# Fewer zero matmuls behind the first scores of a cross-attention and expert kernel

## The chip, the cores and the metric

One Trainium2 chip, eight cores, one program on all of them. Each core takes 2 of the 16 sequences; nothing is exchanged between cores. The metric is the device time of the slowest core in microseconds (us). The chip's cores form two dies, 0 to 3 and 4 to 7.

## The reference

For each sequence of 256 tokens with 256 features (cut to what matters):

```
h   = mha(ln(x), ln(x), ln(x), Wq1, Wk1, Wv1, Wo1, causal=True)     # 16 heads of 16
x   = x + mha(h, ctx, ctx, Wq2, Wk2, Wv2, Wo2, causal=False)
s   = ln(x) @ W_gate + b_gate;  the two best of 8 experts by s
x   = x + sum over the two of s_e * (relu(ln(x) @ W1_e + b1_e) @ W2_e + b2_e)
mha: softmax(q k^T / 4) v @ Wo + bo,   q = xq Wq + bq, and so on
```

All of it in float32. The zero matmuls that the change is about compute nothing of this.

## The kernel before

Every product of full precision is made of three passes over numbers split into a high and a low part (names with HI and LO). TensorE (PE) does the projections, the scores and the expert products; ScalarE (ACT) takes the high part and the exponentials; VectorE (DVE) takes the low part and the row maxima; GpSimd (POOL) takes low parts of weights and the causal mask; SyncE (SP) issues the loads and the copies that stack queries and keys.

The order on all engines is set by one clock of *ticks*, written by hand. `S_AT` says in which tick a score is made, `T_AT` in which tick its transposed form is made for the exponential, `JOBS_AT` in which tick another product ("job") is made, `VALUES_AT` the products with the values. In each tick PE does the score, then the transposed form, then the values, then the jobs, and at the end as many zero matmuls as `WARM_AFTER` has for the tick (lines 1008 to 1025):

```
for tick in TICKS:
    ...
    keep_warm(WARM_AFTER.get(tick, 0))      # L1025
```

`keep_warm(count)` (L798) issues `count` matmuls of 128x512 on a tile of zeros into `o_bank`, which nobody reads at that time. It waits for nothing. A program of this kind is in order on each engine, so what stands behind a zero matmul on PE waits until that has been issued.

The scores of a first unit (sequence 0, first attention) are numbered 0 to 15; 0 to 7 are in ticks 0 to 7, tick 8 has no score, 8 to 15 are in ticks 9 to 16. A score is two matmuls of 128x256 (L973) into one of two banks, `s_bank`. So score g waits until DVE has taken the maximum of score g-2 (`max_done`, g-1). The maximum is two custom instructions, L641 and L644, each with a short one that reads the result out. In tick 3 PE also makes job v1 number 1 (12 matmuls, L810).

On DVE the same ticks bring the low parts of the queries (L734, after ACT's L578), the values (L699), the low part of a weight in tick 9 (L607) and, later, the low parts of the context's keys (`k2`, L734). In tick 9, job `mt` 0 turns the maxima of scores 0 to 7 (L953); ACT copies them (L541) and issues a DMA of its own (L507, `maxima`) that puts them beside the queries. The first transposed form (L986, tick 13) waits for that DMA. Between, in ticks 10 and 11, PE makes `k2` 0 and 1 (L818, six matmuls each).

Of the kernel before, what the change touches and what calls it, by code (L numbers as in the profile page):

```python
# [76 lines left out]
T_START = (13, 22, 30, 41, 58, 66, 75, 84)  # L77
BOTH_HALVES = (0, 1)
WARM_UP = 27
WARM_AFTER = {-19: 6, -3: 8, 3: 4, 4: 8, 5: 5, 6: 3}  # L80
S_AT = {start + i: 8 * m + i for m, start in enumerate(S_START) for i in range(HALF)}
T_AT = {start + i: 8 * m + i for m, start in enumerate(T_START) for i in range(HALF)}

# [88 lines left out]
def build(nc, x, ctxT, watt, w12, wg, bcol, brow, b2, const, out):  # L172
    ctx = ExitStack()
    with ctx:
# [618 lines left out]
        def _(pe):  # L793
# [4 lines left out]
            def keep_warm(count):  # L798
                for _ in range(count):
                    nc.tensor.matmul(o_bank[:], zeros[:, 0:P], zeros, start=True, stop=True)  # L800
# [210 lines left out]
            for tick in TICKS:  # L1011
# [11 lines left out]
                for each in jobs_at(tick):  # L1023
                    job(*each)
                keep_warm(WARM_AFTER.get(tick, 0))  # L1025

# [52 lines left out]
```

How the kernel before makes its waits and increments, by code:

```python
        def queries_wait(engine, u, f, p):  # L292
            f = 0 if u in BOTH_HALVES else f
            moved = [v for v in range(u + 1) if f == 0 or v not in BOTH_HALVES]
            engine.wait_ge(filled_q[f][p], DMA_INC * len(moved))
# [5 lines left out]
        def keys_stacked(engine, u):  # L302
            engine.wait_ge(filled_k, KEY_DMAS * DMA_INC * (u + 1))
# [1 line left out]
        def weights_split(engine, n):  # L305
            on_pool = n in POOL_SPLITS
            engine.wait_ge(w_lo_pool if on_pool else w_lo, sum((k in POOL_SPLITS) == on_pool for k in range(n + 1)))
# [24 lines left out]
            def fill_keys(u):  # L332
                q = u % B
                sp.wait_ge(minus_set[q], 2)
                if u >= B:
                    sp.wait_ge(st_done, H * (q + 1))
                name = "k1" if u < B else "k2"
                for r in range(OFFSET):
                    if r == 0:
                        sp.wait_ge(high[name], 2 * (q + 1))
                    elif r == K_LOW:
                        sp.wait_ge(read[name], 2 * (q + 1))
                    for c in range(2):
                        sp.dma_start(stack_k[q][ROWS * c + r:ROWS * (c + 1):BLOCKS, :, c, :].bitcast(F32),
                                     staging_k[ROWS * c:ROWS * (c + 1), r].bitcast(F32)).then_inc(filled_k, DMA_INC)
# [1 line left out]
            def fill_queries(u, f):  # L349
# [5 lines left out]
                        return  # L355
                    halves = slice(0, 2)
                sp.wait_ge(blocks_set, 1)
                sp.wait_ge(read["q1" if u < B else "q2"], 2 * q + f + 1)
```

## Time and profile before

| | |
|---|---|
| median of 3 runs | 167.84 us (167.6 to 168.9) |
| the profiled execution | 168.7 us, span of the slowest core (2) 167.0 us |
| spans of cores 0 to 7 | 164.8, 162.7, 167.0, 164.7, 165.2, 163.1, 165.2, 162.6 us |
| PE, DVE, ACT, POOL busy on core 2 | 93%, 62%, 55%, 45% |
| zero matmuls (L800) | 61 of PE's 1249 matmuls |

Times in rows are us from the start of the core's span. Busy of PE overlaps: the end of one matmul lies behind the start of the next, so the time between starts tells what one costs in a row of them. PEclk is the granted clock of TensorE: 1.00 is 2.4 GHz, 0.50 is 1.2 GHz, its lower level. In brackets behind a row stands how long the engine was idle before it, and what ended that.

### The profile page before, as it was taken

To read this page: it belongs to the slowest core of one execution; us is meant where nothing else is said; L and a number is where in the kernel's file an instruction comes from. 1 tells how busy PE (TensorE), PEld (TensorE's weight loads), DVE (VectorE), ACT (ScalarE), POOL (GpSimd) and SP (SyncE) were. 2 spreads that over 40 slices of the span, in tenths; PEclk is the share of its full clock that TensorE was granted. 3 is DMA by queue.
4 is the path that set the end of the run, shared out by engine and by line. 5 is a ranking of instruction groups with operands and counts; after the bars stand their busy time and mean duration, and the time that the engine had idled before them with its cause. 6 is when DMAs were issued, how large, how long until landed. Compare 5 with 4: busy or idle time off the path is not lost.

```text
span 167.0 us, 3477 instructions; the slowest of 8 cores (162.6 to 167.0 us)
## 1 busy us (share of the span) xinstructions
PE 154.9 (93%) x1249; PEld 133.7 (80%) x1249; DVE 103.3 (62%) x323; ACT 92.5 (55%) x184; POOL 75.0 (45%) x89
## 2 busy tenths in 40 slices
PE   6999999978979999985899999999999999999991
PEld 5778889867667887754867777697999999999990
DVE  0468354899899748992649795411955855652443
ACT  3056152647857898541848775878443344635430
POOL 8568952877997956420300000105361514453410
PEclk9999999999999999999789999999999999999999
DMA  4999998685364727891280000000000000100001
GB/s 88 243 276 283 231 221 246 142 193 154 105 151 148 206 70 186 180 278 56 46 196 15 2 0 6 2 4 0 0 4 0 0 2 4 63 0 4 0 0 63
DMA packets 15708, 16.15 MB, mean 97 GB/s; under 512 B 1515, under 2 KB 14539, under 8 KB 15691
## 3 DMA queue, kind: packets, MB, share of 16 engines
q1 hardware_dynamic: 15611, 15.86, 36.6%
q8 instruction: 10, 0.16, 0.4%
q14 instruction: 7, 0.06, 0.2%
q10 hardware_dynamic: 80, 0.07, 0.1%
HBM read 7.98 MB, written 0.52 MB: 51 GB/s over the span
## 4 chain that ended last, share of the span: by engine, by line
PE 79%; DVE 6%; DMA 4%; ACT 3%; issue 2%; SPq 2%; ACTq 1%; POOL 0%; DVEq 0%; POOLq 0%
PE g_bank L810 23%; PE s_bank L810 11%; PE o_bank L800 10%; PE t_bank L986 8%; PE s_bank L973 7%; PE o_bank L1007 7%; DMA stack_k<-w_down 4%; PE g_bank L818 4%; PE g_bank L928 2%; SPq L346 2%; ACT prob L500 1%; DVE w_down L734 1%; ACT w_down L578 1%; DVE s_bank L644 1%; PE g_bank L880 1%
## 5 line engine op out<-in xcount | busy, mean ns | idle before, releaser
L500 ACT ACTIVATE prob<-t_bank 128x384 f32<-128x384 f32 (+1 forms) x64 | 32.7, 544 | 10.1 <-PE t_bank L986 8.8
L973 PE MATMUL s_bank<-stack_k,stack_q 128*128 128x256 f32 x128 | 28.6, 308 | 2.2 <-DVE mx L644 1.2
L986 PE MATMUL t_bank<-stack_q,stack_k 128*128 128x256 f32 x128 | 26.3, 295 | 3.4 <-ACT prob L500 1.9
L973 PEld LDWEIGHTS s_bank<-stack_k,stack_q 128*128 128x128 f32 x128 | 19.4, 188 | 8.0 <-issue 5.8
L986 PEld LDWEIGHTS t_bank<-stack_q,stack_k 128*128 128x128 f32 x128 | 19.4, 191 | 6.0 <-ACT prob L500 3.4
L477 POOL TENSOR_TENSOR staging_q<-raw_own,staging_q 128x512 fp32r<-128x512 f32 x10 | 13.0, 1296 | 22.8 <-ACT staging_q L561 22.7
L637 DVE TENSOR_REDUCE mx<-s_bank 128x2 f32<-128x512 f32 x32 | 20.7, 685 | 2.9 <-PE s_bank L973 2.4
L800 PE MATMUL o_bank<-staging_q 128*128 128x512 f32 x61 | 17.6, 440 | 1.4 <-POOL staging_q L410 1.4
L810 PE MATMUL g_bank<-act_t,w_up 128*128 128x256 f32 x132 | 17.6, 283 | 0.0
L810 PEld LDWEIGHTS g_bank<-act_t,w_up 128*128 128x128 f32 x132 | 16.3, 188 | 0.7 <-issue 0.4
L406 POOL TENSOR_TENSOR rstd<-rstd,cst 128x2 f32<-128x2 f32 x4 | 3.1, 774 | 28.7 <-DVE rstd L619 26.7
L800 PEld LDWEIGHTS o_bank<-staging_q 128*128 128x128 f32 x61 | 12.6, 216 | 3.9 <-POOL staging_q L410 1.4
L1007 PE MATMUL o_bank<-prob,val 128*32 128x256 f32 (+1 forms) x256 | 15.4, 358 | 0.0
L472 POOL TENSOR_SCALAR_AFFINE_SELECT prob<-prob 128x256 f32<-128x256 f32 x32 | 13.7, 447 | 3.6 <-ACT prob L500 3.1
L644 DVE CUSTOM_DVE_ANT_0 s_bank<-s_bank,cst 128x256 f32<-128x256 f32 x32 | 14.8, 463 | 0.0
L727 DVE SCALAR_TENSOR_TENSOR sums<-g_bank,wexp,sums 128x256 f32<-128x256 f32 x20 | 8.8, 480 | 8.0 <-PE g_bank L810 7.8
L810 PE MATMUL g_bank<-w_down,staging_q 128*128 128x256 f32 x84 | 11.2, 282 | 0.0
L477 POOL TENSOR_TENSOR o_t<-x_in,o_t 128x512 fp32r<-128x512 f32 x5 | 6.4, 1286 | 10.2 <-ACT o_t L561 10.2
L1007 PEld LDWEIGHTS o_bank<-prob,val 128*32 128x32 f32 x256 | 6.7, 109 | 5.0 <-issue 0.2
L641 DVE CUSTOM_DVE_ANT_0 s_bank<-s_bank,cst 128x128 f32<-128x128 f32 x32 | 9.7, 303 | 1.3 <-PE s_bank L973 1.1
L556 ACT ACTIVATE raw_own<-g_bank,bias 128x256 f32<-128x256 f32 x14 | 5.9, 471 | 8.3 <-PE g_bank L810 8.3
L818 PE MATMUL g_bank<-act_t,w_att 128*128 128x256 f32 x72 | 10.3, 287 | 0.1
(146 smaller groups left out, 291.0 us busy)
## 6 DMA issues: line engine op xcount, KB each, us to landing
stack_k<-w_down SPq DMA_DIRECT2D x24, 128.0 KB, 3.5
stack_q<-staging_q SPq DMA_DIRECT2D x8, 256.0 KB, 4.7
sums<-in_w SPq DMA_DIRECT2D x4, 512.0 KB, 5.6
raw_own<-in_w SPq DMA_DIRECT2D x4, 512.0 KB, 4.5
stack_q<-staging_q SPq DMA_DIRECT2D x16, 128.0 KB, 2.7
prob<-in_watt SPq DMA_DIRECT2D x3, 512.0 KB, 8.0
x_in<-in_x SPq DMA_DIRECT2D x2, 256.0 KB, 5.2
prob<-in_ctxT SPq DMA_DIRECT2D x1, 512.0 KB, 10.6
```

The lines of the kernel that those rows point to most:

```text
L472: nc.gpsimd.affine_select(out=diagonal, in_=diagonal, compare_op=ALU.is_ge, fill=0.0, base=0, pattern=[[0, 2], [1, P]], channel_multiplier ...
L477: nc.gpsimd.tensor_tensor(hid[number % HIDDEN][:, LO], relu[number % HIDDEN][:], hid[number % HIDDEN][:, HI], ALU.subtract).then_inc(hid_l ...
L500: nc.scalar.activation(prob[:, h % HALF, low:], t_bank[n % 2][:, low:], ACT.Exp, scale=HD ** -0.5) \
L637: nc.vector.tensor_reduce(mx[q][:, :, col:col + 1], s[:, :].rearrange("p (c k) -> p c k", c=2), AX.X, ALU.max).then_inc(max_done, 1)
L641: nc.vector.tensor_tensor_reduce(out=s[:, 0:P], in0=s[:, 0:P], in1=cst[:, CAUSAL + P:CAUSAL + 2 * P], scale=1.0, scalar=-3e38, op0=ALU.add ...
L644: nc.vector.tensor_tensor_reduce(out=s[:, S:2 * S], in0=s[:, S:2 * S], in1=cst[:, CAUSAL:CAUSAL + 2 * P], scale=1.0, scalar=-3e38, op0=ALU ...
L800: nc.tensor.matmul(o_bank[:], zeros[:, 0:P], zeros, start=True, stop=True)
L810: last = nc.tensor.matmul(g[:, o * D:(o + 1) * D], still[:, a, c, o * P:(o + 1) * P], moving[:, b, c, :], start=(c == 0 and a == b), stop= ...
L818: last = nc.tensor.matmul(g[:, 0:S], weights[:, a, c, o * P:(o + 1) * P], data[:, b, c, :], start=(c == 0 and a == b), stop=(c == C2 - 1 a ...
L973: return nc.tensor.matmul(s_bank[g % 2][:, c * S:(c + 1) * S], stack_q[q][:, at(h), c * P:(c + 1) * P], stack_k[q][:, at(h), h % 2, :], st ...
L986: return nc.tensor.matmul(t_bank[n % 2][:, col:col + S], stack_k[u % B][:, at(h), h % 2, c * P:(c + 1) * P], stack_q[u % B][:, at(h), :], ...
L1007: last = nc.tensor.matmul(o_bank[32 * i:32 * i + 32, lo:base + S], val[q][:, c, h, :], src, start=(c == 0), stop=(c == 1), skip_group_chec ...
```

## The change

The table of zero matmuls has one each in ticks 3 to 8 in place of 4, 8, 5 and 3 in ticks 3 to 6: 6 in place of 20. The entries for ticks -19 and -3 and the 27 at the start stay. No other table, wait or engine is touched.

```diff
-WARM_AFTER = {-19: 6, -3: 8, 3: 4, 4: 8, 5: 5, 6: 3}
+WARM_AFTER = {-19: 6, -3: 8, 3: 1, 4: 1, 5: 1, 6: 1, 7: 1, 8: 1}
```

PE's instructions in the ticks 3 to 10, before. L800 are the zero matmuls, L973 x2 is one score and x4 two, L953 is job `mt` 0 and the L818 behind it is `k2` 0:

```order
L810 MATMUL g_bank<-w_att,act_t 128x256 x12
L800 MATMUL o_bank<-staging_q 128x512 x4
L973 MATMUL s_bank<-stack_k,stack_q 128x256 x2
L800 MATMUL o_bank<-staging_q 128x512 x8
L973 MATMUL s_bank<-stack_k,stack_q 128x256 x2
L800 MATMUL o_bank<-staging_q 128x512 x5
L973 MATMUL s_bank<-stack_k,stack_q 128x256 x2
L800 MATMUL o_bank<-staging_q 128x512 x3
L973 MATMUL s_bank<-stack_k,stack_q 128x256 x4
L953 MATMUL g_bank<-cst,mx 8x128 x2
L973 MATMUL s_bank<-stack_k,stack_q 128x256 x2
L818 MATMUL g_bank<-act_t,w_att 128x256 x6
```

All but the zero matmuls keeps its place between its neighbours. The same place now, from v1 on (L810) to job `mt` 0:

```order
L810 MATMUL g_bank<-w_att,act_t 128x256 x12
L800 MATMUL o_bank<-staging_q 128x512
L973 MATMUL s_bank<-stack_k,stack_q 128x256 x2
L800 MATMUL o_bank<-staging_q 128x512
L973 MATMUL s_bank<-stack_k,stack_q 128x256 x2
L800 MATMUL o_bank<-staging_q 128x512
L973 MATMUL s_bank<-stack_k,stack_q 128x256 x2
L800 MATMUL o_bank<-staging_q 128x512
L973 MATMUL s_bank<-stack_k,stack_q 128x256 x2
L800 MATMUL o_bank<-staging_q 128x512 x2
L973 MATMUL s_bank<-stack_k,stack_q 128x256 x2
L953 MATMUL g_bank<-cst,mx 8x128 x2
```

Scores 4 to 7 now stand one zero matmul behind their forerunner. The last two zero matmuls stand together between scores 7 and 8, since tick 8 has no score; before, nothing stood there. The other engines have the same instructions in the same order.

## Rows read from the trace of the kernel before

**Rows 1.** The page: its head, and PE's granted clock in 40 slices.

```profile
span 167.0 us, 3477 instructions; the slowest of 8 cores (162.6 to 167.0 us)
...
PEclk9999999999999999999789999999999999999999
```

**Rows 2.** The cores: span and mean granted clock.

```profile
core 2: 167.0 us, clock 0.989
...
core 4: 165.2 us, clock 1.000
```

**Rows 3.** Chain of waits, core 2, 26 to 40 us: start, duration, what.

```profile
27.67 0.93 PE o_bank L800 x4
...
28.84 1.84 PE o_bank L800 x8
...
30.91 1.16 PE o_bank L800 x5
...
32.30 0.69 PE o_bank L800 x3
```

**Rows 4.** PE in order of time, core 2: start, duration, instructions.

```profile
32.84 0.86 PE L973 MATMUL s_bank<-stack_k,stack_q 128*128 128x256 f32 x4
34.15 0.38 PE L953 MATMUL g_bank<-cst,mx 128*8 128x128 f32 x2 [0.46 <-DVE mx L644]
```

**Rows 5.** DVE in order of time, core 2.

```profile
28.70 0.48 DVE L734 SCALAR_TENSOR_TENSOR staging_q<-g_bank,bias,staging_q 128x256 fp32r<-128x256 f32 x1 [2.38 <-ACT staging_q L578]
...
30.95 0.46 DVE L644 CUSTOM_DVE_ANT_0 s_bank<-s_bank,cst 128x256 f32<-128x256 f32 x1
...
31.58 0.46 DVE L644 CUSTOM_DVE_ANT_0 s_bank<-s_bank,cst 128x256 f32<-128x256 f32 x1
...
32.34 0.30 DVE L641 CUSTOM_DVE_ANT_0 s_bank<-s_bank,cst 128x128 f32<-128x128 f32 x1 [0.24 <-PE s_bank L973]
...
33.27 0.30 DVE L641 CUSTOM_DVE_ANT_0 s_bank<-s_bank,cst 128x128 f32<-128x128 f32 x1 [0.19 <-PE s_bank L973]
...
33.87 0.33 DVE L641 CUSTOM_DVE_ANT_0 s_bank<-s_bank,cst 128x128 f32<-128x128 f32 x1
...
36.89 0.48 DVE L734 SCALAR_TENSOR_TENSOR w_down<-g_bank,bias,w_down 128x256 fp32r<-128x256 f32 x1 [0.19 <-ACT w_down L578]
```

**Rows 6.** Core 2, a later score in step with DVE: maximum, score, maximum.

```profile
38.48 0.46 DVE L644 CUSTOM_DVE_ANT_0 s_bank<-s_bank,cst 128x256 f32<-128x256 f32 x1
...
39.66 0.30 DVE L641 CUSTOM_DVE_ANT_0 s_bank<-s_bank,cst 128x128 f32<-128x128 f32 x1
```

**Rows 7.** PE in order of time, core 2: that later score.

```profile
39.15 0.47 PE L973 MATMUL s_bank<-stack_k,stack_q 128*128 128x256 f32 x2 [0.16 <-DVE mx L644]
```

**Rows 8.** PE in order of time, core 0: scores 7 and 8.

```profile
34.62 0.86 PE L973 MATMUL s_bank<-stack_k,stack_q 128*128 128x256 f32 x4
```

**Rows 9.** Core 0, DVE: scores 5, 6, 7, 8.

```profile
33.57 0.47 DVE L644 CUSTOM_DVE_ANT_0 s_bank<-s_bank,cst 128x256 f32<-128x256 f32 x1
...
34.13 0.30 DVE L641 CUSTOM_DVE_ANT_0 s_bank<-s_bank,cst 128x128 f32<-128x128 f32 x1
...
35.05 0.30 DVE L641 CUSTOM_DVE_ANT_0 s_bank<-s_bank,cst 128x128 f32<-128x128 f32 x1 [0.18 <-PE s_bank L973]
...
35.65 0.33 DVE L641 CUSTOM_DVE_ANT_0 s_bank<-s_bank,cst 128x128 f32<-128x128 f32 x1
```

**Rows 10.** Stretches of 1 us, core 2: length, busy by engine, PEclk, DMA, GB/s.

```profile
81.00:82.00 1.00, 1.00 (x7) 0.66 0.00 0
82.00:83.00 1.00, 1.00 (x7) 0.50 0.57 110
```

**Rows 11.** PE in order of time, core 2, around the fall of its clock.

```profile
79.86 0.51 PE L986 MATMUL t_bank<-stack_q,stack_k 128*128 128x256 f32 x2 [1.92 <-ACT prob L500]
...
81.27 2.72 PE L810 MATMUL g_bank<-w_att,act_t 128*128 128x256 f32 x12
```

**Rows 12.** PE in order of time, core 6: the same 12 matmuls.

```profile
81.18 1.56 PE L810 MATMUL g_bank<-w_att,act_t 128*128 128x256 f32 x12
```

## The prediction

> **What bounds the kernel now.** I read the page first: core 2 is the slowest, and PE is granted its full clock in nearly all slices [rows 1]. The list of cores then says what core 2 owes to itself: it stands 1.8 us behind core 4, the next [rows 2]. The chain of waits shows that the zero matmuls are on the path: 20 of them in 0.93 + 1.84 + 1.16 + 0.69 = 4.62 us, 0.231 us each [rows 3]. Removing 14 would take 3.2 us off PE. It is not 3.2 us of the kernel, since the scores between them also wait for DVE, two scores back.
>
> The rows of DVE show how much of it is. DVE is idle for 2.38 us until ACT gives it the low part of the queries at 28.70, and the maxima of scores 3 and later stand behind that in program order [rows 5]. ACT's wait is for a DMA, and no zero matmul is ahead of that. So the zero matmuls of tick 3, and most of tick 4's, fill time that PE would wait anyway. From score 4 on DVE has work without a pause but for 0.24 us before score 6 and 0.19 us before score 7 [rows 5]. These 0.43 us are all that DVE can win here: they are what the zero matmuls cost, as DVE sees it.
>
> **The change, part by part.** Scores are numbered as in the ticks.
>
> *With the clock as it is.* Rows of a later score give the shortest round of the pair of banks: the maximum ends at 38.48 + 0.46 = 38.94, PE starts the next score of that bank at 39.15, 0.21 later, and DVE starts on it at 39.66, 0.51 after that [rows 6, 7]. On core 2 the maximum of score 4 ends at 30.95 + 0.46 = 31.41, so score 6 can reach DVE at 31.41 + 0.72 = 32.13; it was 32.34 [rows 5]. The maximum of score 5 ends at 32.04, so score 7 could be there at 32.76 where it was 33.27: 0.51 sooner. Score 6's maximum (32.13 + 0.67 = 32.80, with 0.67 as for score 7, whose maximum starts at 33.27 and ends 0.21 before mt 0's start at 34.15 [rows 4, 5]) lets score 8 come at 33.52, where it was 33.87: 0.35 sooner. Job mt 0 waits for score 7's maximum alone [rows 4], so it, ACT's copy, its DMA and ACT's low part of k2 0, which DVE awaits at 36.89 [rows 5], come 0.5 sooner. DVE's own line gains 0.35. What is late next is this line of DVE's, not PE. Core 2's gain: 0.35 to 0.5 us.
>
> On core 0 ACT gets its data later and DVE is more nearly the bound. Score 5's maximum ends at 33.57 + 0.47 = 34.04, so score 7 can be there at 34.76 and was at 35.05; score 6 is at 34.13, its maximum ends at 34.80, so score 8 can be there at 35.52 and was at 35.65 [rows 8, 9]. Core 0's gain: 0.13 to 0.3 us. The two added zero matmuls behind score 7 take 2 x 0.23 and end before score 8 may start on either core (33.5 - 0.5 = 33.0 on core 2 against 32.25 + 0.24 + 0.46 = 32.95, just so). They are free while the clock is full. The gain ought to be kept: until the expert products PE's work follows these maxima, and behind them PE has nearly no idle time.
>
> *The clock.* What the zero matmuls hid is that PE has little to do here. Now, from the end of v1 at 27.67, where the zero matmuls begin [rows 3], to score 8 at about 33.0 there are 4 scores, 0.24 each (30.91 less 28.84 + 1.84 [rows 3]), and 6 zero matmuls: 2.3 us of issue in 5.3. Score 4 and its zero matmul are done at 28.4, and until score 6 at 31.6 only score 5 and one zero matmul follow, 0.5 us in 3.2. In this execution the clock fell once on core 2, to 0.50, 1.2 GHz, after 81 us [rows 10]; ahead of that PE had been idle for 1.92 us and then had less than 1.4 us to the 12 matmuls of a job [rows 11]. The new stretch has two pauses, of about 1.5 and 1.2 us, with one score and one zero matmul between them; it is emptier over its length than that one.
> The Trainium skill (TensorE: Matmul & The Clock Gate, Part 1: The HAM clock gate) speaks against this change: the lower clock is the default, and it is activity that lifts it. By that rule the clock falls here on most cores and the sum is the first case below; read from the granted clock of before alone, full in these ticks, it would be the second.
>
> The price of a low clock is read from the same 12 matmuls of 128x256: 2.72 us low [rows 11] against 1.56 us full on core 6 [rows 12], so 0.097 us more for each, 0.19 for a score, and, as my estimate by its 512 columns, as much for a zero matmul. If the level is low from score 6 to score 8 on core 0: score 6, a zero matmul, score 7, two zero matmuls are issued in 2 x 0.43 + 3 x 0.42 = 2.1 us from 33.6, so score 8 is issued at 35.7 and reaches DVE some 0.7 later, 36.4 against 35.65: 0.8 us later than before. On core 2 it is 31.6 + 2.1 + 0.7 = 34.4 against 33.87: 0.5 later. If it falls so that it is low behind score 8, the 12 matmuls of k2 0 and 1 take 1.2 us more, of which ACT's issue of the DMA and its copies hide most: k2 0 starts one score behind mt 0, at about 34.6, and its six take half of 1.56, so it is done near 35.4, and DVE had ACT's copy of it at 36.89 only [rows 4, 5, 12]. Lower bound of this term: nothing, all under DVE; upper: 0.8. I take 0.5 lost, less the 0.15 gained on such a core, since where exactly it falls differs from core to core: net +0.3 us on the slowest core.
>
> **Sum.** 168.7 + 0.3 = 169.0 us against the profiled execution. That one is 0.9 above the median of the runs shown, 167.84, so 168.1 us for the median.
>
> **The rivals**, within 1% being 166.2 to 169.5 us, about what a measurement here can tell from no change:
>
> 1. The clock falls somewhere in 31 to 36 us on the slow cores, for one stretch of some 3 us as at 81, and costs about what DVE gains back: -0.2 to +0.8, so 167.6 to 168.7. For it: the emptiness above. Against: core 4 went through the same late ticks in which core 2's clock fell, and has 1.000 in the mean [rows 2]. Chance 0.50, forecast 168.1.
> 2. The clock stays full. Then -0.15 to -0.5 us, 167.3 to 167.7. For it: a zero matmul behind each score may do what eight did. Chance 0.28.
> 3. Slower: the low level stays for a second stretch, through k2, scores 9 to 12 and the first transposed forms. It decides from the point where k2 0, due to end at 35.4 on core 2, starts low and k2 1 does too. The 12 matmuls of k2 then take 1.2 us more, and with the 0.5 of the scores before that is 1.7 us; if nothing hides it, mt 0, scores 9 to 12 and k2, 0.2 + 0.96 + 1.56 = 2.7 us, are doubled. So 1.7 to 2.7: 169.5 to 170.5. For it: PE has little to do in the low stretch itself if that begins early, so nothing lifts the level. Against: from 34 us on PE is nearly full again, and at 85 the level was back after one stretch (the slices behind it are full [rows 1]). Chance 0.13.
> 4. Faster: by the shift, the fall at 81 us no longer meets 12 matmuls on the slowest core. Core 2 would end near core 4, 165.2 + 1.7 = 166.9 of own time; with the gain 166.5, in the median 165.7 to 167. Nothing in the change aims there, and with eight cores one or the other meets it. Chance 0.06.
>
> That the change doesn't do what it says is a small matter: tick 8 has no score, so five scores have a zero matmul behind them and one has two. That leaves 0.03 for the rest.
>
> **How the numbers follow.** Time 168.1, case 1. The range takes in cases 1 and 2 and their neighbours, and from case 3 the lower part: 167.0 to 169.6; case 4 below and the rest of 3 above are left out, some 0.18. The likeliest case alone would have 167.5 to 168.9. Faster by over 1%: 0.04, a part of case 4. Slower by over 1%: 0.12, nearly all of case 3. Within 1%: 0.84.
>
> **What would show it.** Step one: DVE's 0.24 and 0.19 us of idle time before scores 6 and 7 are gone or moved, and mt 0 on a core with a full clock starts 0.3 to 0.5 sooner. Step two: PE idle before scores 5, 6 and 7, waiting for L644. Step three: PEclk under 1.00 in slices between 30 and 37 us on several cores, with rows of scores some 0.2 longer than their 0.47, and DVE waiting for PE there. The prediction is wrong in its middle step if the clock is 1.00 throughout and the time does not fall, or if mt 0 is sooner and the transposed scores (L986) are not: then a DMA sets their start. It is wrong as a whole if k2's six matmuls take 1.3 us on most cores and the time is above 169.6.

## The result, and the profile after

Measured beside the kernel before, the change is faster by 0.6%: the ratio to the kernel before is 0.994, 95% interval 0.991 to 0.997, about 1.0 us (means of 167.20 and 168.24 us). This ratio, like every ratio below, counts only fast runs, those within 1.5% of the fastest of their kernel and with both dies alike: here 14 of 20 with the change and 17 of 20 before.

The medians of all 20 are 167.65 and 168.46 us, 0.8 apart. All executions but one of 178.32 us, in which two cores had a clock of 0.827 in the mean, give 167.77 and 168.50 us, a ratio of 0.996 (0.992 to 0.999 by resampling).

Measured again (number 9 below) the ratio was 0.995, 0.989 to 1.001, from 5 runs of 12; all 12 have a mean of 168.62 us against 168.37 in 29 of the kernel before, a ratio of 1.002 (0.996 to 1.007). The mean span of a core, less noisy, is 163.6 us against 164.3 in the same executions, a ratio of 0.996 (0.994 to 0.998). So a core gains 0.7 us in the mean, which is clear of noise, while the gain of the slowest of eight is weak: it is seen in the first measurement and not confirmed by the repeat. The forecast was 0.3 us slower; in the first measurement the change went the other way by more than its interval.

The page of the changed kernel, with its head, the busy time of the engines and PE's granted clock:

```profile
span 166.1 us, 3449 instructions; the slowest of 8 cores (161.0 to 166.1 us)
PE 152.1 (92%) x1235; PEld 131.0 (79%) x1235; DVE 103.9 (63%) x323; ACT 92.7 (56%) x184; POOL 75.0 (45%) x89
PEclk9999999999999999998699999999999999999999
```

PE has 14 instructions less (1235 matmuls where it had 1249). The list of cores says more, since it shows how far apart they now are:

```profile
core 0: 161.0 us, clock 0.997
...
core 4: 166.1 us, clock 0.990
```

Before, no core was under 162.6 us. Cores 0 and 2 now end at 161.0 and 161.1. The slowest, core 4, had its clock low from 78.0 us on, as core 2 had before [rows 10].

Who waits for whom on PE, core 4, 22 to 45 us (engine, line, waited for: us in total, times, longest):

```profile
PE s_bank L973 <- DVE mx L644: 3.7, 5, 1.9
```

In the place of the zero matmuls PE waits for DVE before the scores, 3.7 us in all. And this is core 0 of the changed kernel, PE in order of time:

```profile
28.61 0.51 PE L973 MATMUL s_bank<-stack_k,stack_q 128*128 128x256 f32 x2 [0.18 <-DVE mx L644]
...
30.34 0.48 PE L973 MATMUL s_bank<-stack_k,stack_q 128*128 128x256 f32 x2 [1.01 <-DVE mx L644]
...
32.37 0.38 PE L953 MATMUL g_bank<-cst,mx 128*8 128x128 f32 x2 [0.15 <-DVE mx L644]
```

Job mt 0 (L953) starts at 32.37, where core 2 of before had 34.15 [rows 4]: 1.8 us sooner, not 0.5. Score 5 is at 28.61, where eight zero matmuls held it until 30.5 on core 2 of before. But this compares two cores whose queries came at different times, so that time has to be taken out first.

**Two bounds.** To read this, one more row is needed for each core: the start of ACT's first copy of the queries (L578 on `staging_q`), which waits for a DMA. I call it R. On core 7 of the kernel before, ACT, and then PE:

```profile
25.95 1.27 ACT L578 ACTIVATE staging_q<-g_bank,bias 128x512 fp32r<-128x512 f32 x2 [1.34 <-DMA stack_q<-staging_q]
```

```profile
27.58 1.09 PE L800 MATMUL o_bank<-staging_q 128*128 128x512 f32 x4
...
28.75 2.00 PE L800 MATMUL o_bank<-staging_q 128*128 128x512 f32 x8
30.59 0.40 PE L973 MATMUL s_bank<-stack_k,stack_q 128*128 128x256 f32 x2
...
34.23 0.38 PE L953 MATMUL g_bank<-cst,mx 128*8 128x128 f32 x2 [0.46 <-DVE mx L644]
```

R was at 25.95 there, and none of the scores 4 to 8 waited for DVE: PE's own row of zero matmuls set mt 0, 8.28 us behind R. I call the start of the first zero matmul of tick 3, here 27.58, P; mt 0 is 6.65 us behind it. Over all cores of both kernels:

| start of mt 0, us | before | with the change |
|---|---|---|
| cores with R under 28.1 | 34.15 to 34.35 (five cores), P + 6.62 to 6.65, R + 6.2 to R + 8.3 | R + 5.67 (four cores) |
| cores with R over 28.1 | R + 5.96, 5.96, 5.97 (three cores) | R + 5.67 to 5.68 (four cores) |

R itself went from 25.95 to 29.97 over the cores before, and from 26.50 to 28.50 with the change. So before, mt 0 was at the later of P + 6.64, about 34.2 us here, and R + 5.96; now it is at R + 5.67. Put the P and R of the eight cores with the change into the rule of before: their mt 0 would be 1.4 to 2.2 us later on the four with an R under 28.1 and 0.3 to 1.1 on the others, 1.2 in the mean. That is the gain at mt 0. That the change moves R itself is not shown: the mean R of a profile is 28.15 us before, 27.64 with the change, 27.27 in its repeat and 28.17 with no zero matmul at all in these ticks.

Does the gain reach the end? The first transposed form (L986) does not show it: it is 2.8 to 4.4 us behind mt 0 before and 3.5 to 4.3 with the change, since it waits for the DMA of the maxima. But the first expert product (L906) lies 72.6 to 73.4 us behind mt 0 on five of the six cores of before whose clock did not fall before 100 us, and 72.8 to 73.4 on four of five with the change. The sixth and the fifth (core 6 of each) have 74.2 and 75.1. So on most undisturbed cores what is gained at mt 0 is still there at L906.

### The profile page after: what moved, and what is told of

Its sections match the earlier page's. It is cut to its first block, busy times and chain, and to the rows that moved or that the text cites. A ratio compares the mean times of both kernels' runs of the same rounds, so it can differ in the third digit from the quotient of the medians.

```text
span 166.1 us, 3449 instructions; the slowest of 8 cores (161.0 to 166.1 us)
## 1 busy us (share of the span) xinstructions
PE 152.1 (92%) x1235; PEld 131.0 (79%) x1235; DVE 103.9 (63%) x323; ACT 92.7 (56%) x184; POOL 75.0 (45%) x89
## 4 chain that ended last, share of the span: by engine, by line
PE 73%; DMA 10%; DVE 6%; SPq 4%; ACT 3%; issue 1%; ACTq 0%; POOL 0%; DVEq 0%; POOLq 0%
PE g_bank L810 21%; PE s_bank L810 11%; PE t_bank L986 8%; PE o_bank L1007 8%; PE s_bank L973 8%; PE o_bank L800 7%; DMA stack_q<-staging_q 4%; PE g_bank L818 4%; DMA raw_own<-in_w 3%; DMA stack_q<-mrow 3%; SPq L346 2%; PE g_bank L928 2%; SPq L362 2%; PE g_bank L934 1%; DVE s_bank L644 1%
## 5 line engine op out<-in xcount | busy, mean ns | idle before, releaser
L973 PE MATMUL s_bank<-stack_k,stack_q 128*128 128x256 f32 x128 | 29.4, 314 | 5.5 <-DVE mx L644 4.5
L973 PEld LDWEIGHTS s_bank<-stack_k,stack_q 128*128 128x128 f32 x128 | 19.7, 193 | 11.8 <-issue 7.6
L986 PE MATMUL t_bank<-stack_q,stack_k 128*128 128x256 f32 x128 | 26.4, 296 | 2.5 <-DMA stack_q<-mrow 1.9
L986 PEld LDWEIGHTS t_bank<-stack_q,stack_k 128*128 128x128 f32 x128 | 19.6, 193 | 4.9 <-DMA stack_q<-mrow 2.3
L810 PE MATMUL g_bank<-act_t,w_up 128*128 128x256 f32 x132 | 17.6, 283 | 0.0
L810 PEld LDWEIGHTS g_bank<-act_t,w_up 128*128 128x128 f32 x132 | 16.3, 188 | 0.7 <-issue 0.4
L406 POOL TENSOR_TENSOR rstd<-rstd,cst 128x2 f32<-128x2 f32 x4 | 3.1, 774 | 28.3 <-DVE rstd L619 27.3
L800 PE MATMUL o_bank<-staging_q 128*128 128x512 f32 x47 | 14.6, 454 | 1.4 <-POOL staging_q L410 1.4
L644 DVE CUSTOM_DVE_ANT_0 s_bank<-s_bank,cst 128x256 f32<-128x256 f32 x32 | 14.8, 463 | 0.0
L800 PEld LDWEIGHTS o_bank<-staging_q 128*128 128x128 f32 x47 | 10.2, 224 | 3.5 <-POOL staging_q L410 1.4
L810 PE MATMUL g_bank<-w_down,staging_q 128*128 128x256 f32 x84 | 11.2, 282 | 0.0
L818 PE MATMUL g_bank<-act_t,w_att 128*128 128x256 f32 x72 | 10.3, 287 | 0.1
```

The source lines that it names most:

```text
L644: nc.vector.tensor_tensor_reduce(out=s[:, S:2 * S], in0=s[:, S:2 * S], in1=cst[:, CAUSAL:CAUSAL + 2 * P], scale=1.0, scalar=-3e38, op0=ALU ...
L810: last = nc.tensor.matmul(g[:, o * D:(o + 1) * D], still[:, a, c, o * P:(o + 1) * P], moving[:, b, c, :], start=(c == 0 and a == b), stop= ...
L818: last = nc.tensor.matmul(g[:, 0:S], weights[:, a, c, o * P:(o + 1) * P], data[:, b, c, :], start=(c == 0 and a == b), stop=(c == C2 - 1 a ...
L973: return nc.tensor.matmul(s_bank[g % 2][:, c * S:(c + 1) * S], stack_q[q][:, at(h), c * P:(c + 1) * P], stack_k[q][:, at(h), h % 2, :], st ...
L986: return nc.tensor.matmul(t_bank[n % 2][:, col:col + S], stack_k[u % B][:, at(h), h % 2, c * P:(c + 1) * P], stack_q[u % B][:, at(h), :], ...
```

## The experiments

In the tables of an experiment "low" is the share of cores (8 in each run that the comparison counts) whose mean clock was under 0.9925; one stretch at 1.2 GHz, 3.4 us in the rows of 1 us, takes 0.010 off a core's mean. Numbers 1 to 4, 5 to 8 and 9 to 11 ran on three chips, each group beside the kernel before on its own chip, so ratios of different groups differ by the chip too. In the expectations the bound of PE's row is still given as a fixed time, 34.2 us, and not as P + 6.64.

**1. No zero matmul in ticks 3 to 8.**

```diff
-WARM_AFTER = {-19: 6, -3: 8, 3: 1, 4: 1, 5: 1, 6: 1, 7: 1, 8: 1}
+WARM_AFTER = {-19: 6, -3: 8}
```

> No zero matmul in ticks 3 to 8. R is the start of ACT's first L578 on staging_q on a core. Theory of two bounds: before, mt 0 (L953) started at the later of 34.2 us and R + 5.96; with the change at R + 5.67, by DVE's line alone. Then this kernel too has mt 0 at R + 5.67, and the time is 0.994 of before, like the change's. Rival, the clock matters: with nothing to do between the scores the clock falls on more than 5 of 8 cores between 30 and 37 us, and what the low level costs shows as mt 0 or the first L986 0.3 us or more later against R than on cores with a full clock; ratio 0.997 to 1.003.

Ratio 0.993 (0.989 to 0.996). The clock fell between 30 and 35 us on seven of eight cores of the profile. Core 7, stretches of 1 us (length; busy of PE, PEld, DVE, ACT, POOL; PEclk; DMA; GB/s):

```profile
32.00:33.00 1.00, 0.87 (x4) 0.66 (x5) 0.71 (x5) 0.00 (x0) 1.00 (x2) 0.50 1.05 174
...
35.00:36.00 1.00, 1.00 (x11) 1.00 (x9) 0.76 (x7) 0.69 (x1) 0.90 (x2) 1.00 0.81 218
```

Before the fall PE had been idle for 1.31 and 1.24 us ahead of two scores. The four cores whose clock fell after 33 us or not at all had mt 0 at R + 5.66 or 5.67 once more, the four that fell before at R + 5.70 to 5.97. The start of L906 lies a median 79.05 us behind R on the nine cores of the change, this kernel and number 8 whose clock was full (78.5 to 80.7), and 79.6 on the eight whose clock was low between 30 and 38 us only (79.2 to 81.2), two of them (this kernel's 4 and 6) for twice the length, 6.8 us. So a fall here costs some 0.5 us on its core; the two ranges overlap, and with the repeat (number 9) taken in the medians are 79.2 and 79.6. Low in 0.87 of the cores, and the kernel is still faster than before, by 0.995 (0.992 to 0.999) with all 12 executions too: both theories are half right. DVE's line sets mt 0, and the fall has a price, but one that is smaller than what the zero matmuls had cost.

**2 and 3. Only the first two rows cut, and only the last two.**

```diff
-WARM_AFTER = {-19: 6, -3: 8, 3: 1, 4: 1, 5: 1, 6: 1, 7: 1, 8: 1}
+WARM_AFTER = {-19: 6, -3: 8, 3: 1, 4: 1, 5: 5, 6: 3}                 # 2
+WARM_AFTER = {-19: 6, -3: 8, 3: 4, 4: 8, 5: 1, 6: 1, 7: 1, 8: 1}     # 3
```

> Zero matmuls in rows of 1, 1, 5 and 3 in ticks 3 to 6: only the first two rows are cut. Theory of two bounds: the mark of 34.2 us goes down by 10 zero matmuls, 2.3 us, to 31.9, and mt 0 is at R + 5.96 on every core; early cores gain up to 1.8 us, late ones nothing, ratio 0.996 to 0.998. Rival, the gain comes from the 0.3 us that late cores win behind score 5: ratio 1.000, since these rows are as before.

> Zero matmuls in rows of 4 and 8 in ticks 3 and 4, one each in ticks 5 to 8: only the later rows are cut. Theory of two bounds: score 5 stays at 30.5 us, so mt 0 is at the later of 33.3 us and R + 5.67: early cores gain 0.9, late ones 0.3; ratio 0.996 to 0.998. Rival, all of the gain is that of the early cores' tick 4: ratio 0.999 to 1.000.

Number 2: 0.995 (0.992 to 0.998). Mt 0 was at R + 5.96 or 5.97 on three cores with a full clock and R of 27.3 to 27.8, as expected; two with R of 26.2 and 26.4 were at 32.4 and 33.0, P + 4.34 and 4.35, where PE's row is the bound (31.9 was expected, from a fixed time in place of P). Where R was over 29 (three cores) the clock fell and mt 0 was at R + 7.1 to 7.2. Core 6, PE:

```profile
32.20 0.51 PE L973 MATMUL s_bank<-stack_k,stack_q 128*128 128x256 f32 x2 [2.75 <-DVE mx L644]
32.54 2.17 PE L800 MATMUL o_bank<-staging_q 128*128 128x512 f32 x5
34.51 0.63 PE L973 MATMUL s_bank<-stack_k,stack_q 128*128 128x256 f32 x2
...
37.51 0.38 PE L953 MATMUL g_bank<-cst,mx 128*8 128x128 f32 x2 [0.69 <-DVE mx L644]
```

Behind 2.75 us of idle time the clock falls, at 32.7 us, and the five zero matmuls stand in the way for 1.97 us from start to start. The first L986 is at R + 10.02 all the same, as on the cores with a full clock (R + 9.7 to 9.9). But the loss of 1.2 us at mt 0 comes back behind it: L906 is at R + 79.5 to 80.7 on these three cores, against R + 78.7 and 79.0 on the two whose clock did not fall before 100 us. A row of five zero matmuls behind a long wait does harm at once when the clock falls.

Number 3: 0.996 (0.991 to 1.000). On the six cores with R under 28 mt 0 was at 32.9 to 33.2 (four) and 34.7 to 34.8 (two), 6.6 to 7.9 behind R but P + 5.63 to 5.66 on all six: the two had come to the end of tick 3 1.5 to 2 us later. On the two with a late R at R + 5.67 and 5.68. Low in 0.21 of the cores only. The mean span of all cores in the counted runs, which is less noisy than the slowest, has for before 164.8 us, for number 2 163.6, for number 3 163.9. By these ratios either part alone gives most of what the whole gives, and their intervals overlap with the whole's. Number 2 takes time off the cores with an early R only, number 3 off both kinds. The two ratios are not apart by their intervals; the rows of mt 0 are what decides.

**4. The change, and zero matmuls in the late waits.**

```diff
+WARM_AFTER = {-19: 6, -3: 8, 3: 1, 4: 1, 5: 1, 6: 1, 7: 1, 8: 1, 57: 3, 59: 5}
...
+                if tick in (57, 59):
+                    pe.wait_ge(heads_out, 4)
```

> The change, with 3 zero matmuls more at the end of tick 57 and 5 at the end of tick 59 (behind the wait that the values of tick 62 have anyway), where PE waits near 75 and 78 us and where the clock fell on one or two cores of both kernels. If the late fall of the clock sets the slowest core: no core has a clock under 1.00 between 73 and 86 us and the ratio is 0.986 to 0.990 of before. Rival, one core or the other is late for another reason, or the added matmuls delay scores 45 and 47: ratio 0.994 or above.

The added wait keeps these zero matmuls behind the values of the group before. The ratio is 0.995 (0.991 to 0.998), so the rival holds. No core had a low clock between 73 and 100 us, where the change had two. But cores that had no long wait there pay for the zero matmuls. Core 5, PE:

```profile
75.05 1.30 PE L800 MATMUL o_bank<-staging_q 128*128 128x512 f32 x5
...
76.43 0.40 PE L986 MATMUL t_bank<-stack_q,stack_k 128*128 128x256 f32 x2
```

In the changed kernel without them, core 0 had only 0.30 us of idle time before that L986; here five zero matmuls take 1.14 us. L906 starts 73.7 us behind mt 0 on this core, and 73.9 to 75.5 on the other five with no fall before 100 us, against 72.8 to 73.4 on four undisturbed cores of the change.

**5. More zero matmuls in the kernel before.**

```diff
-WARM_AFTER = {-19: 6, -3: 8, 3: 4, 4: 8, 5: 5, 6: 3}
+WARM_AFTER = {-19: 6, -3: 8, 3: 4, 4: 12, 5: 5, 6: 3}
```

> The kernel before with 12 zero matmuls in place of 8 in tick 4, so 4 more, 0.92 us of PE. Theory of two bounds: mt 0 starts at the later of 35.1 us and R + 5.96; cores with R under 28.2 are 0.9 later, those with R over 29.2 as before; ratio 1.002 to 1.005. Rival, PE has slack here on every core: 1.000 and mt 0 at 34.2 on early cores. Rival two, the chain goes through all zero matmuls: 1.0055 and mt 0 0.9 later on all cores.

1.006 (1.002 to 1.010). Five cores with R under 27.4 had mt 0 at 35.0 to 35.5, one with 25.80 at 34.4; the two with R of 30.1 had R + 5.97 and 5.98, as with eight. Core 4, PE:

```profile
28.62 2.91 PE L800 MATMUL o_bank<-staging_q 128*128 128x512 f32 x12
...
35.01 0.38 PE L953 MATMUL g_bank<-cst,mx 128*8 128x128 f32 x2 [0.46 <-DVE mx L644]
```

This is the dose: four zero matmuls more, 0.92 us, put mt 0 at P + 7.53 to 7.56 on the six early cores, 0.9 more than P + 6.64, and at the same R + 5.97 as before on the late ones. The ratio is at the rival's figure of 1.0055, not in my 1.002 to 1.005; the rows rule that rival out, and the interval holds both.

**6 and 7. A weight load taken away from beside the copies,** in the change and in the kernel before.

```diff
-LOADS_AT = {-2: [3], 12: [4], ...
+LOADS_AT = {4: [3], 12: [4], ...
```

> The change, and the load of weights number 3 (512 KB) is issued in tick 4 in place of tick -2, so it is not ahead of the key and query copies on SP's queue and does not run beside them. If R is set by DMA traffic, R is under 27.5 us on nearly all cores, mt 0 follows at R + 5.67, and the ratio is 0.985 to 0.990. Rival, R is set by the issue on SP or by the copies themselves: R as before and 0.993 to 0.995.

> The kernel before with the same load in tick 4. Theory of two bounds: an earlier R is worth little here, since mt 0 stays at 34.2 us on every core whose R is under 28.2; ratio 0.996 to 0.999. Rival, the zero matmuls are no bound and the time follows R as with the change: 0.990.

Both are slower, 1.035 (1.027 to 1.044) and 1.034 (1.028 to 1.041), for a reason that neither theory had. The changed kernel so altered, core 7, ACT:

```profile
37.80 0.63 ACT L489 ACTIVATE w_up<-sums 128x512 fp32r<-128x512 f32 x1 [8.46 <-DMA sums<-in_w]
38.33 0.36 ACT L541 ACTIVATE mrow<-g_bank 8x256 fp32r<-8x256 f32 x1
```

ACT stands at the split of these weights until 37.8, and behind it in order is the copy of the maxima; the first L986 is at R + 14.4 to 16.0. So as runs of time they say nothing on the zero matmuls. As to the rows they say what they were made for: R was 26.0 to 27.8 on all eight cores of number 6 and 26.2 to 28.2 in number 7, where three cores of before had over 29. In the 11 other profiles 26 of 88 cores had an R over 28.2, in these two none of 16, so the moved load has to do with the late ones; whether by its traffic beside the copies or by its place ahead of them on SP's queue is not shown. And mt 0 followed R at 5.67 to 5.71 on all eight cores of number 6, but stayed at 33.4 to 34.9 in number 7, P + 6.63 to 6.65 on each.

**8. The wait of ACT in the late stretch moved.**

```diff
-    ... 54: [18], 56: [19], 59: [20], 67: [21],
+    ... 54: [18], 61: [19], 64: [20], 67: [21],
```

> The change, and ACT's high part of weight 19 (it waits for the key copies of the last unit, up to 3.1 us in tick 56) moved to tick 61, that of weight 20 from 59 to 64. If this wait is what makes the slowest cores late in 75 to 80 us: PE no longer waits for the exponential there, no core's clock falls between 73 and 86 us, L906 starts at mt 0 + 72.5 to 73.5 on all cores, ratio 0.985 to 0.988. Rival, the wait comes back at the scores of the last unit, which need the same copies: 0.992 to 0.995.

0.996 (0.992 to 1.001): no gain over the change. Core 1, PE:

```profile
76.74 0.79 PE L986 MATMUL t_bank<-stack_q,stack_k 128*128 128x256 f32 x2 [1.98 <-DMA stack_q<-mrow]
77.33 1.48 PE L818 MATMUL g_bank<-o_t,w_att 128*128 128x256 f32 x6
```

The wait for the exponential is gone and another is late in its place, the small copy of the maxima (DMA `stack_q<-mrow`), 1.98 us, and the clock falls there as well, on three cores of eight in 74 to 77 us. In the changed kernel core 6 had waited 1.08 us for the same copy. That it is the traffic of the key copies beside it was not tested.

**9 to 11. The change again, and versions with the gap filled.** On all cores of the change PE waits 1.01 us or so before score 6 once score 5 is made. Four zero matmuls more, 0.92 us, fit in there, and one more goes ahead of score 5.

```diff
-WARM_AFTER = {-19: 6, -3: 8, 3: 1, 4: 1, 5: 1, 6: 1, 7: 1, 8: 1}
+WARM_AFTER = {-19: 6, -3: 8, 3: 1, 4: 2, 5: 5, 6: 1, 7: 1, 8: 1}            # 10
+WARM_AFTER = {-19: 6, -3: 8, 3: 1, 4: 2, 5: 5, 6: 1, 7: 1, 8: 1, 59: 2}     # 11, with the wait of number 4
```

> The change itself, beside the others on one chip: ratio 0.991 to 0.997 as measured, mt 0 at R + 5.67 on all cores.

> The change with 2 zero matmuls in tick 4 and 5 in tick 5, where PE waits 1.0 us for DVE on every core, so they should cost nothing. If the price of the change is that the clock falls more often: mt 0 still at R + 5.67, cores with a low level in the runs fall from 0.48 to 0.35 or less of all, and the time is 0.2 to 0.4 us under the change's, ratio 0.990 to 0.992. Rival, the falls that matter are those after 73 us: the share of early falls drops and the ratio stays at 0.993 to 0.995.

> As the kernel before in this list, with 2 zero matmuls at the end of tick 59 as well, 0.46 us where PE waits 0.3 us or more for ACT. If the late fall sets the slowest core and 2 are enough to prevent it: no low level after 73 us and 0.5 us under the other, ratio 0.987 to 0.990. Rival, they cost 0.2 us and prevent little: 0.992 to 0.995.

| | ratio | low | mean span of a core | mean of all executions |
|---|---|---|---|---|
| before, same chip | 1 | 0.22 | 164.4 us | 168.37 us (29) |
| 9, the change again | 0.995 (0.989 to 1.001) | 0.55 | 163.2 us | 168.62 us (12) |
| 10, gap filled | 0.992 (0.988 to 0.997) | 0.33 | 163.4 us | 167.88 us (12) |
| 11, and two late | 0.996 (0.991 to 1.001) | 0.30 | 163.4 us | 167.94 us (12) |

In number 10 mt 0 was at R + 5.67 or 5.68 on all eight cores, with none low before 73 us; two fell at 77 and 78. In number 9 two cores fell at 31 and 38 (mt 0 at R + 6.34 on the first), and three at 75 to 76. So the fill is free at mt 0 while the clock is full, and share and ratio are as expected. But it does not always keep the clock up: number 11 has the same rows early, and its core 2, with R at 29.71 and a wait of 2.16 us before score 5, fell at 32 with the five zero matmuls behind it, mt 0 at R + 6.48, the harm of number 2 once more. That number 10 makes the kernel faster than the change is not shown, the intervals overlap. Number 10 is the version I would keep: its interval is clear of 1 and its early stretch has no fall in the profile; over all 12 executions its gain is smaller, 0.997 (0.993 to 1.002). Number 11's two late ones prevent little: one core fell at 77 all the same.

## Why the prediction was wrong

**The cover of the first zero matmuls: wrong, and this is the step that failed.** The prediction says that those "of tick 3, and most of tick 4's, fill time that PE would wait anyway". That was true of core 0, and in part of core 2, the two cores whose rows I read [rows 5, 8, 9]. On core 2 R was 27.97, one of the latest of the five early cores. On cores 1, 5 and 7 of the same trace R was 26.97, 27.26 and 25.95, mt 0 was 7.0 to 8.3 behind it, and the zero matmuls were the bound through tick 4. The prediction's statement that DVE's 0.43 us of idle time "are all that DVE can win here" fails there too. The gain at mt 0 of a core with an early R is P + 6.64 less R + 5.67. For core 2's R that is 0.5 us, as predicted; over the five early cores of before it is 0.5 to 2.6, and for core 0 of the change 1.8. The sum took 0.15 us for this term.

**The gain of a late core: right.** Forecast 0.13 to 0.3 us; measured, R + 5.96 became R + 5.67, 0.29. That DVE is what is late next was right too [rows 6, 7]: PE now waits for L644 before scores 5 and 6 (not before 7, as forecast).

**Taking it on one core that is the slowest: wrong.** I charged the change at the late core, as if it were always late. R is not a core's own: core 0 had 29.97 in one profile, 26.70 in the next and 30.14 in experiment 5. The slowest core is whichever has the worst sum of R, the late wait and a fall, so what an early core gains comes into the median as well. The mean span of a core fell by 1.2 us in the counted runs of number 9 (164.4 to 163.2) and by 0.7 in all of them; the median of the slowest fell by 0.8 where 20 runs of each were made.

**The price of a low clock: right in size.** A zero matmul when low was put at 0.42 us; in experiment 2 three take 1.26 from start to start (34.93 to 36.19). The loss on a core was put at 0.5, and is about 0.5. What was wrong is where I set it: on all slow cores. This is the sum's other failed term: the 0.5 us were charged in full to the slowest core, and in the profile of the change one core of eight fell in this stretch, core 1 at 33.1, in the repeat one, core 4 at 31.4. The pause before score 5 was at most 0.6 us on the four early cores, shorter than the 1.5 worked out; but of the four late ones, with pauses of 0.9 to 1.9 us, three did not fall either, and why core 1 alone did stays open. In the runs 0.48 of cores had at least one fall anywhere. The rule of the Trainium skill (TensorE: Matmul & The Clock Gate, Part 1: The HAM clock gate), that the lower clock is the default and activity lifts it, agrees with the share of cores with a low stretch: 0.19 to 0.31 with 20 zero matmuls, about 0.5 with 6, 0.87 with none. The case that the prediction hung on it, a fall on most cores between 31 and 36 us, came with no zero matmul and not with 6.

**The rivals.** Case 2, a full clock and a gain, was given 0.28 and comes nearest, but with 0.15 to 0.5 us it is too small by about half for the same reason as above. Case 3, slower by a second low stretch, does exist: core 4 of experiment 9 was low for 6.8 us from 31.4 on, as were two cores of experiment 1. But its L906 came 79.6 us behind R, so it paid some 0.5 us and not the 1.7 to 2.7 that I had added up from PE's matmuls; that waits behind them took up the rest is argued. Case 4, that the late fall would go by the shift, was rightly held small: it stayed, at 75 and 78 us. The range, 167.0 to 169.6, holds the median of 167.65, and within 1% was right; the sign was not. That the median lies well inside the range is in part luck: the range was set around 167.84 us, the median of 3 runs, where 20 gave 168.46, and the same distances from that would give 167.6 to 170.2.

What stays open is how much of the slowest core's gain is left, since the change also makes falls more frequent, and how much of it is R's share and how much the late stretch's. Within the counted runs of the change the slowest core had a low clock in 13 of 14, and cores with none ended at a median of 162.0 against 164.7 for those with one. In the profiles of the change and its repeat L906 was at R + 80.2 to 81.9 on the five cores that fell after 73 us, and at R + 78.5 to 80.7 on the nine with no fall, so most of what could still be won seems to lie in the late wait and its fall, and none of the three edits tried there (numbers 4, 8 and 11) won it.

## What to carry to other kernels

Where a filler instruction stands in order on an engine, ask on every core, not on the slowest, whether the wait that it fills is there: a wait for a DMA that ends anywhere in 4 us makes a fixed row of fillers right on one core and the bound on the next. Put fillers in a pause whose length follows from the kernel's own chain (here 1.0 us between two maxima), not ahead of one that a transfer sets; even there they do harm if a late transfer has let the clock fall just before (core 2 of number 11). And set the price of a low clock against what the filler costs: here no filler at all, with 0.87 of the cores low, was still faster than 20. And since the slowest of eight cores sets the time, look at the spread too: a change can speed up the mean core and give part of it back by making long cores more frequent.

## What the runs showed that I had not expected

The start of one ACT copy behind a DMA moved between 25.8 and 30.5 us from core to core and run to run of like programs, and with the change mt 0 followed it to within 0.01 us (R + 5.67) on nearly every core whose clock was full until then. The other bound was as sharp: P + 6.62 to 6.65 on all 13 cores, of the kernel before and of number 7, where the 20 zero matmuls were the later one. And moving one load of 512 KB by six ticks cost 3.4%, since its split stands ahead of the maxima's copy on ACT.
